# A two-layer graph network on one core: clears, table stores and reloaded products are rearranged

## The chip, the cores and the metric

The kernel runs on one core of a Trainium2 chip. The metric is the device time of one execution in microseconds (us). The core has five engines with queues of their own: PE (TensorE), DVE (VectorE), ACT (ScalarE), POOL (GpSimd) and SP (SyncE), which here only issues DMAs.

## The reference, cut to what matters

```python
# 6250 nodes with 96 features, 200000 edges sorted by dst, 17 attributes per edge
h = relu(layernorm(x))
w = relu(edge_attr @ W1.T + b1) @ W2.T + b2          # one row of 96 per edge
agg = segment_sum(w * h[src], dst)                   # layer 0: products summed by target node
x = x + relu(h @ Ws.T + bs + agg @ Wn.T + bn)
h = relu(layernorm(x))
out = segment_sum(h[src] @ W + b, dst)               # layer 1: sums over the same edges
deg = clip(segment_sum(1, dst), 1)
return x + out / deg
```

## The kernel before, in words

The 6250 nodes are 49 tiles of 128 (`TILES`), handled as 7 blocks of 7 tiles (`BLOCKS`, `Q`). The edges are 196 groups of 1024 (`GROUPS`), taken from the highest target node down, in four slots (`S`).

**Normalisation.** For each block, VectorE takes the mean and subtracts it (`center`, L1180 to L1184), GpSimd squares the result (L720), VectorE sums the squares and turns them into a variance (`normal_stage`, L1190, L1192), ScalarE takes the root (`root_of`, L777), VectorE the reciprocal (`normal_end`, L1197), and ScalarE multiplies and clips (`normal_of`, seven instructions per block at L802). SyncE then stores the block to `node_table` in DRAM (L517). VectorE runs block t's `center`, then block t-1's `normal_stage`, then block t-2's `normal_end`. After each square GpSimd clears a part of the two arrays of sums, `acc_rows[0]` (6464 columns) and `acc_rows[1]` (6560 columns), in eight memsets (`clear_part`, L715). Ahead of table store 5 SyncE waits for `w1_ready` and issues the store of the split weights (L514), four stores of split edge attributes (L504) and a load (L508).

**The loop over edge groups.** GpSimd waits once for all seven table stores (`table_out`) and then fetches the source rows of every edge with one indirect DMA per 128 edges (L736), 1563 in all, eight per group. It may begin group g+4 once VectorE has multiplied group g (`msg_done`, L1491), since there are four buffers. PE makes the edge weights (L970, L979) and sums the products by target (`aggregate`, L1001); VectorE builds the one-hot matrices (L1262) and adds the sums (L1433). SyncE walks over the same groups and issues each group's loads in order; in its group 1 it also issues `bounds()` (L587 on).

**Layer 1 by counts.** While the loop runs, PE also counts edges between source and target nodes (L992), ScalarE evicts the counts to one of two stages (`stages`, L848), and each of 34 *turns* of counts is written to `counts_dram` (`keep`, L855). A turn's counts are multiplied with the finished features of layer 1 (`apply`, L1014: two products of one matmul per tile for each *piece* of tiles), then folded, and merged into the sums (L1391, L1398, L1037, L1408). Features of a block are finished in the loop for blocks 6 to 1 (`UPDATE`) and for block 0 after it (`update_products` into `w_ps`, then the VectorE steps L1437 to L1473, whose end is counted by `dve_up`). Between them block 0's features are stored (L546), and VectorE waits for that store before L1451.

Pieces are of three kinds. 28 pieces use the tiles whose features are ready when their turn closes (`EVENTS`, straight from the stage). `AGAIN` = 19 pieces are loaded again from `counts_dram` into a half of a buffer (`halves`, L561 on) and applied in the loop from slot 134 on, one every two groups where no other piece is. The rest are 37 `LATE` pieces after the loop, loaded through a ring of eight buffers (L552): three of 21 tiles that do not need block 0 (turns 1, 2, 3), and then for every turn one piece with all tiles below those done, 434 tiles together, which needs block 0. Together the late pieces have 497 tiles, that is 994 matmuls. Turn 33 is the last to close; its piece of 42 tiles has slot 194, so PE runs its two products behind the aggregates of groups 194 and 195.

After the last merge the sums are multiplied by W (L1161), divided, added to x and stored.

Of the kernel before, what the change touches and what calls it, by code (L numbers as in the profile page):

```python
# [9 lines left out]
ALU = mybir.AluOpType  # L10
# [49 lines left out]
AGAIN = 19  # L60
# [80 lines left out]
LEFT = [(t, TILES - EARLY[t] - n * HALF_TILES) for n in range(2) for t in range(TURNS) if TILES - EARLY[t] - (n + 1) * HALF_TILES >= Q]  # L141
EVENTS = [Event(t, TILES - EARLY[t], TILES, CLOSE[t] + 1) for t in range(TURNS) if EARLY[t]]
TAKEN = {e.slot + m for e in EVENTS for m in range(CHUNKS)}
AT = READY[1] + 1
for n in range(AGAIN):
    while AT in TAKEN or AT + 1 in TAKEN:
        AT += 1
    t, hi = LEFT[n]
    EVENTS.append(Event(t, hi - HALF_TILES, hi, AT, n))
    AT += CHUNKS  # L150
# [4 lines left out]
LATE = []  # L155
for t, hi in LEFT[AGAIN:]:
    LATE.append((t, hi - HALF_TILES, hi))
    REST[t] = hi - HALF_TILES
# [7 lines left out]
assert all(0 < hi - lo <= HALF_TILES for _, lo, hi in LATE) and AT < GROUPS - 4  # L166
# [19 lines left out]
def gnn_program(nc, x, src_ids, src_cols, dst_ids, dst_flat, edge_flat, w1b, w2t, b2, wst, bs, wnt, bn, w, b, out):  # L186
# [12 lines left out]
    with ExitStack() as ctx:  # L199
# [181 lines left out]
        acc_ready = sem("acc_ready")  # L381
        trans_done = sem("trans_done")
# [99 lines left out]
        def _(sp):  # L482
# [65 lines left out]
            def load_counts(r):  # L548

                t, lo, hi = LATE[r]  # L550
# [4 lines left out]
            def load_again(e):  # L555
# [6 lines left out]
                sp.dma_start(halves[e.again % 2].rearrange("p t n -> p (t n)"),  # L562
                             counts_dram[e.turn, :, e.lo * CW:e.hi * CW]).then_inc(again_in[e.again % 2], 16)
# [37 lines left out]
            for g in range(GROUPS):  # L601
# [19 lines left out]
                if g == 1:  # L621
                    bounds()
# [21 lines left out]
            store_block(BLOCKS - 1, ORDER[-1])  # L644
            for r in range(RING, len(LATE)):
                sp.wait_ge(applied, JOBS + CHUNKS * (r - RING + 1))
# [8 lines left out]
            with sp.If(wide > 0):  # L655
                for u in range(RING):
                    sp.wait_ge(counts_in[u], 16 * len(range(u, len(LATE), RING)))
# [38 lines left out]
        def _(pool):  # L696
# [5 lines left out]
                               pattern=[[-1, P]], channel_multiplier=1).then_inc(pool_consts, 1)  # L702
            pool.iota(iota16[:, :], [[1, HALF]], base=0, channel_multiplier=0,
# [4 lines left out]
            pool.memset(gat[0], 0.0).then_inc(acc_ready, 1)  # L708
            pool.memset(xb[:, :, :], 0.0).then_inc(acc_ready, 1)

            def clear_part(n):

                rows, part = acc_rows[n % 2], (W + NPAD + W) // 4
                width = rows.shape[1]
                pool.memset(rows[:, n // 2 * part:width if n // 2 == 3 else (n // 2 + 1) * part], 0.0).then_inc(acc_ready, 1)  # L715

            for it in range(BLOCKS):
# [3 lines left out]
                clear_part(it)  # L721
# [5 lines left out]
            clear_part(BLOCKS)  # L727
# [3 lines left out]
            pool.wait_ge(acc_ready, 10)  # L731
# [42 lines left out]
        def _(act):  # L774
# [40 lines left out]
            normal_of(BLOCKS - 1)  # L815

# [123 lines left out]
        def _(pe):  # L940
# [141 lines left out]
            def late_apply(r, m):  # L1082
                t, lo, hi = LATE[r]
                job = JOBS + CHUNKS * r + m
                if m == 0:
                    pe.wait_ge(counts_in[r % RING], 16 * (r // RING + 1))
# [6 lines left out]
                apply(job, banks[(2 * r + m) % len(banks)], ring[r % RING], (lo, hi), m)  # L1093
# [75 lines left out]
        def _(dve):  # L1169
# [47 lines left out]
            for turn in range(BLOCKS):  # L1217
# [6 lines left out]
                if turn == 5:  # L1224
                    dve.wait_ge(w1_step, 3)
# [481 lines left out]
```

## Time and profile before

| what | value |
|---|---|
| median of 3 runs | 2247.96 us (2247.07 to 2251.43) |
| the profiled execution | 2243.05 us |
| its span, first to last instruction | 2241.2 us |
| PE busy | 1917.7 us (86%) |
| VectorE busy | 1634.8 us (73%) |
| GpSimd busy | 1528.8 us (68%) |
| ScalarE busy | 932.4 us (42%) |

All durations further down are from the profiled execution, whose own time is 1.85 us above its span. In a row of the timeline the first number is the start from the span's beginning and the second the duration, both in us; "x7" is the number of instructions merged into the row, and the bracket tells how long the engine sat idle before it and what ended that. A duration counts from where the engine took the instruction up, so it contains time in which it was held.

### The profile page before, as it was taken

Reading aid. Unit: us, or ns where it says so; the run is one execution under the profiler, and the core shown is the slowest. Engines: PE = TensorE matmul, PEld = TensorE weight load, DVE = VectorE, ACT = ScalarE, POOL = GpSimd, SP = SyncE. Lnnn points to the kernel's source line nnn. Section 1 sums busy time; section 2 is a strip of 40 time slices with the busy share of each in tenths; the row PEclk is TensorE's granted clock in tenths of the full one; section 3 lists DMA queues with packets and bytes.
Section 4 is the critical chain, followed back from the end, with each engine's and each line's share of the span. In section 5 each row is a group of like instructions: output and inputs, shape, how many; then the busy total and the mean of one; then the engine's idle time right before and its main releaser. Section 6 shows DMA issues by size and latency. Waiting matters only on the chain.

```text
span 2241.2 us, 44092 instructions
## 1 busy us (share of the span) xinstructions
PE 1917.7 (86%) x13883; PEld 1432.3 (64%) x13884; DVE 1634.8 (73%) x5009; ACT 932.4 (42%) x1611; POOL 1528.8 (68%) x1605
## 2 busy tenths in 40 slices
PE   0877989899899989888898888999998998768997
PEld 0765555566666666666666666776776777656776
DVE  7878878787787777776776668777677888764445
ACT  3213656666565555554455334333333343330001
POOL 5777777777777777777777777777777777772000
PEclk9966999999899999999989888999999999888997
DMA  5433655535444343343433433444444444334651
GB/s 142 125 92 74 199 181 175 183 114 157 119 113 145 110 137 101 88 116 89 107 83 81 105 80 101 130 121 136 115 121 129 122 127 122 104 112 145 244 183 44
DMA packets 175746, 278.55 MB, mean 124 GB/s; under 512 B 89063, under 2 KB 129303, under 8 KB 168266
## 3 DMA queue, kind: packets, MB, share of 16 engines
q1 hardware_dynamic: 120620, 140.18, 19.9%
q0 software_dynamic: 50016, 76.92, 16.4%
q10 hardware_dynamic: 4896, 58.72, 6.8%
q8 instruction: 118, 1.93, 0.4%
q14 instruction: 96, 0.79, 0.1%
HBM read 185.63 MB, written 90.04 MB: 123 GB/s over the span
## 4 chain that ended last, share of the span: by engine, by line
POOL 59%; issue 21%; PE 11%; DVE 5%; DMA 2%; POOLq 1%; DVEq 0%; ACT 0%; SPq 0%
POOL gat L736 58%; PE apply_ps L1014 2%; PE count_ps L1014 2%; DMA gat<-node_table,idx 2%; PE hid_ps L1014 2%; PE w_ps L979 1%; PE count_ps L992 1%; PE agg_ps L1037 1%; PE agg_ps L1001 1%; DMA idx<-src_ids 1%; PE count_ps L1161 1%; DVE stat L1192 1%; DVE h_all L1420 1%; DVE hot L1391 1%; DVE arena L1491 1%
## 5 line engine op out<-in xcount | busy, mean ns | idle before, releaser
L736 POOL DMA_INDIRECT gat<-node_table,idx x1563 | 1502.4, 961 | 487.3 <-issue 485.5
L848 ACT ACTIVATE stage_words<-count_ps 128x490 f32 (+6 forms) x1208 | 658.1, 545 | 886.2 <-PE count_ps L992 768.9
L979 PE MATMUL w_ps<-w2t_sb,arena 97*128 97x96 f32 x3136 | 487.2, 308 | 225.4 <-DVE arena L1491 223.4
L1420 DVE TENSOR_SCALAR h_all<-iota,num_now 128x490 f16<-128x490 f16 (+6 forms) x1568 | 621.6, 396 | 69.8 <-PE count_ps L992 62.5
L979 PEld LDWEIGHTS w_ps<-w2t_sb,arena 97*128 97x128 f32 x3136 | 461.5, 222 | 284.8 <-DVE arena L1491 262.9
L992 PE MATMUL count_ps<-h_all 128*128 128x490 f16 (+6 forms) x2416 | 576.7, 346 | 22.0 <-ACT stage_words L848 15.2
L1422 DVE TENSOR_SCALAR h_all<-iota,num_now 128x256 f16<-128x256 f16 (+1 forms) x1568 | 448.0, 286 | 0.0
L1491 DVE TENSOR_TENSOR arena<-w_ps,gat 128x768 f32<-128x768 f32 x196 | 186.9, 954 | 253.6 <-DMA gat<-node_table,idx 253.3
L992 PEld LDWEIGHTS count_ps<-h_all 128*128 128x128 f16 x2416 | 225.4, 108 | 216.9 <-issue 110.6
L1001 PEld LDWEIGHTS agg_ps<-hot,arena 128*96 128x96 f32 x3136 | 318.4, 177 | 22.7 <-issue 9.8
L1001 PE MATMUL agg_ps<-hot,arena 128*96 128x96 f32 x3136 | 323.2, 260 | 0.0
L783 ACT ACTIVATE arena<-hid_ps 96x1024 f32<-96x1024 f32 x196 | 199.3, 1017 | 107.6 <-PE hid_ps L970 103.7
L970 PE MATMUL hid_ps<-arena 54*96 54x512 bf16 x1176 | 192.5, 439 | 53.4 <-DMA arena<-edge_parts 53.4
L1014 PE MATMUL apply_ps<-parts_rows,stage_words 128*128 128x291 bf16 x1659 | 219.8, 288 | 0.0
L1014 PEld LDWEIGHTS apply_ps<-parts_rows,stage_words 128*128 128x128 f16 x1659 | 161.5, 97 | 52.5 <-issue 0.4
L1262 DVE TENSOR_TENSOR hot<-w_ps,rel 128x768 f32<-128x768 f32 x196 | 185.9, 949 | 6.9 <-PE w_ps L979 6.6
L970 PEld LDWEIGHTS hid_ps<-arena 54*96 54x96 bf16 x1176 | 62.4, 131 | 144.4 <-issue 129.4
L1391 DVE TENSOR_REDUCE merge_rows<-apply_ps 128x97 f32<-128x291 f32 x98 | 44.8, 457 | 99.2 <-PE apply_ps L1014 99.0
L1014 PE MATMUL apply_ps<-parts_rows,acc 128*128 128x291 bf16 x861 | 114.5, 287 | 0.0
L1014 PEld LDWEIGHTS apply_ps<-parts_rows,acc 128*128 128x128 f16 x861 | 83.4, 97 | 25.8
L1408 DVE TENSOR_TENSOR acc<-acc,agg_ps 97x128 f32 (+1 forms) x172 | 57.9, 337 | 37.6 <-issue 19.7
L932 ACT ACTIVATE stage_words<-acc 97x896 f32<-97x896 f32 x7 | 6.5, 947 | 164.8 <-DVEq L1654 154.0
(163 smaller groups left out, 1013.0 us busy)
## 6 DMA issues: line engine op xcount, KB each, us to landing
acc<-counts_dram SPq DMA_DIRECT2D x22, 1344.0 KB, 7.7
gat<-node_table,idx POOLq DMA_INDIRECT x1563
edge_parts<-arena SPq DMA_DIRECT2D x196, 108.0 KB
arena<-edge_parts SPq DMA_DIRECT2D x392, 54.0 KB
arena<-edge_flat SPq DMA_DIRECT2D x49, 288.0 KB
counts_dram<-stage_words ACTq DMA_DIRECT2D x5, 2688.0 KB
counts_dram<-stage_words ACTq DMA_DIRECT2D x4, 3136.0 KB
stage_words<-counts_dram SPq DMA_DIRECT2D x9, 1344.0 KB, 6.7
```

The costliest lines, as they stand in the source:

```text
L736: pool.indirect_dma_start(gat[s][:, j, :], None, table[0], bass.IndirectOffsetOnAxis(ap=idx[s][:, j:j + 1], axis=0)).then_inc(gat_in[s], 16)
L783: nc.scalar.activation(hid[0:D, :], hid_ps[0:D, :], ACT.Relu).then_inc(relu_done, 1)
L848: nc.scalar.activation(stages[t % 2][:, :, bass.ds(at_column + part * x.nodes, x.nodes)], count_ps[fill % BANKS][:, 0:x.keys].rearrange("p ...
L970: last = nc.tensor.matmul(hid_ps[0:D, half * HALF:(half + 1) * HALF], w1_rows[rows, k, :], ea[s][rows, :], start=(k == 0), stop=(k == K3 - 1))
L979: last = nc.tensor.matmul(w_ps[:, j, 0:D], hid[:, j * P:(j + 1) * P], w2t_sb[:, :], start=True, stop=True)
L992: last = nc.tensor.matmul(count_ps[fill % BANKS][:, 0:x.keys].rearrange("p (q r) -> p q r", q=Q), low_hot(v, tile, part * P, (part + 1) * ...
L1001: last = nc.tensor.matmul(agg_ps[0:D, 0:W], msg[g % 2][:, j, :], hot32[g % 2][:, j, :], start=(j == 0), stop=(j == J - 1))
L1014: last = nc.tensor.matmul(bank, counts[:, tile - lo, m * P:(m + 1) * P], parts1_rows[:, tile, 0:R * D1], start=(tile == lo), stop=(tile == ...
L1262: nc.vector.tensor_tensor(to, iota_ps.unsqueeze(1).to_broadcast(shape), rel[:, g, :].unsqueeze(2).unsqueeze(3).to_broadcast(shape), ALU.is ...
L1420: nc.vector.tensor_scalar(key_hot(v, tile, x), iota16[:, 0:x.keys].rearrange("p (q r) -> p q r", q=Q), now[:, 0, j:j + 1], None, ALU.is_equal)
L1422: last = nc.vector.tensor_scalar(low_hot(v, tile, 0, x.parts * P), iota16[:, 0:x.parts * P], now[:, 1, j:j + 1], None, ALU.is_equal)
L1491: nc.vector.tensor_tensor(msg[g % 2], w_ps[:, :, 0:D], gat[s], ALU.mult).then_inc(msg_done, 1)
```

## The change

1. The eight `clear_part` memsets between GpSimd's squares are gone. GpSimd clears 3200 columns of `acc_rows[1]` before the normalisation; VectorE clears `acc_rows[0]` and the other 3360 columns of `acc_rows[1]` after its bounds, and `xb` in `clear_stage1`, where `load_block` now waits for it.
2. The seven table stores come first on SyncE's queue; the wait for `w1_ready`, the weight store, the four edge stores and the load stand behind them. VectorE's third part of the weights and of the edges (`edge_third(0)`) moves from turn 5 to behind the normalisation.
3. The last block is multiplied and clipped by one VectorE instruction instead of seven of ScalarE.
4. `bounds()` is issued in SyncE's group 0 instead of 1.
5. `AGAIN` is 21. The pieces of the first turns are cut in another way, but all in all the loop still has 1169 tiles and the late part 497. The two added reloads are of 21 tiles each; the last slot of a reload is 186 instead of 182. Turn 33's piece of 42 tiles leaves the loop and is the first late piece, taken from its stage without a load (`STAGED`). The late list is then: this one, one of 21 tiles (turn 17) that does not need block 0, and the same 34 pieces with 434 tiles as before.
6. Block 0's features are stored ahead of the loads into stage 1, which wait until the staged piece is applied.

```diff
-AGAIN = 19
+AGAIN = 21
...
+STAGED = (TURNS - 1, TILES - EARLY[-1], TILES)
+EVENTS = [Event(t, TILES - EARLY[t], TILES, CLOSE[t] + 1) for t in range(TURNS - 1) if EARLY[t]]
...
+LATE = [STAGED]
...
             for it in range(BLOCKS):
                 sp.wait_ge(normal_done, it + 1)
-                if it == 5:
-                    sp.wait_ge(w1_ready, 1)
-                    sp.dma_start(w1_parts, w1_split[:, :, :]).then_inc(w1_out, 16)
-                    store_edges(0)
-                    load_edges(1)
                 sp.dma_start(nodes(table[0][it * Q * P:(it + 1) * Q * P, :]), h_sb[:, it * Q:(it + 1) * Q, 0:D]).then_inc(table_out, 16)
...
+            sp.wait_ge(w1_ready, 1)
+            sp.dma_start(w1_parts, w1_split[:, :, :]).then_inc(w1_out, 16)
+            store_edges(0)
+            load_edges(1)
             sp.wait_ge(w1_out, 16)
             load_w1_rows()
...
                 if n == 0:
                     sp.wait_ge(root_out, 16 * BLOCKS)
+                    sp.wait_ge(xb_zeroed, 1)
...
-                sp.wait_ge(applied, early_jobs(TURNS - 2 + u))
+                sp.wait_ge(applied, early_jobs(TURNS - 2) if u == 0 else JOBS + CHUNKS)
...
-                if g == 1:
+                if g == 0:
                     bounds()
...
+            store_block(BLOCKS - 1, ORDER[-1])
             stage_done_with(1)
...
+            pool.memset(gat[0], 0.0).then_inc(acc_ready, 1)
+            pool.memset(acc_rows[1][:, 0:CLEARED], 0.0).then_inc(acc_ready, 1)
...
             for it in range(BLOCKS):
...
                 pool.tensor_tensor(xc[:, it * Q:(it + 1) * Q, :], rows, rows, ALU.mult).then_inc(squared, 1)
-                clear_part(it)
...
-            normal_of(BLOCKS - 1)
...
+                counts = ring[(r - 1) % RING] if r > 0 else stages[t % 2][:, lo:hi, :]
...
-                if turn == 5:
-                    dve.wait_ge(w1_step, 3)
-                    nc.vector.tensor_tensor(w1_split[:, 2, :], w1b_sb, w1_split[:, 1, :], ALU.subtract).then_inc(w1_ready, 1)
-                    edge_third(0)
...
+            dve.wait_ge(dve_norm, BLOCKS)
+            dve.wait_ge(normal_done, BLOCKS - 1)
+            h = h_sb[:, (BLOCKS - 1) * Q:TILES, 0:D]
+            nc.vector.scalar_tensor_tensor(h, h, 0.0, stat[:, 3, (BLOCKS - 1) * Q:TILES].unsqueeze(2).to_broadcast([P, Q, D]),
+                                           ALU.max, ALU.mult).then_inc(normal_done, 1)
+            dve.wait_ge(w1_step, 3)
+            nc.vector.tensor_tensor(w1_split[:, 2, :], w1b_sb, w1_split[:, 1, :], ALU.subtract).then_inc(w1_ready, 1)
+            edge_third(0)
...
+            nc.vector.memset(acc_rows[0], 0.0).then_inc(acc_ready, 1)
+            nc.vector.memset(acc_rows[1][:, CLEARED:FRONT + NPAD + CW], 0.0).then_inc(acc_ready, 1)
             dve.wait_ge(weights_in, 128)
             nc.vector.tensor_tensor(wst_sb[D:D1, :], wst_sb[D:D1, :], wnt_sb[D:D1, :], ALU.add).then_inc(dve_consts, 1)
```

## Rows read from the trace of the kernel before

**Rows 1.** The page: costliest group of GpSimd (busy, mean ns, idle before).

```profile
L736 POOL DMA_INDIRECT gat<-node_table,idx x1563 | 1502.4, 961 | 487.3 <-issue 485.5
```

**Rows 2.** Timeline: GpSimd's first and last gather, and VectorE's last product.

```profile
53.17 1.12 POOL L736 DMA_INDIRECT gat<-node_table,idx  x1 [11.19 <-issue]
...
2030.70 0.94 POOL L736 DMA_INDIRECT gat<-node_table,idx  x1 [0.30 <-issue]
...
2033.18 0.96 DVE L1491 TENSOR_TENSOR arena<-w_ps,gat 128x768 f32<-128x768 f32 x1 [4.73 <-DMA gat<-node_table,idx]
```

**Rows 3.** Timeline: product of group 14, and the first gather of group 18.

```profile
212.93 0.94 DVE L1491 TENSOR_TENSOR arena<-w_ps,gat 128x768 f32<-128x768 f32 x1
...
233.15 0.95 POOL L736 DMA_INDIRECT gat<-node_table,idx  x1 [0.30 <-issue]
```

**Rows 4.** Timeline of the normalisation: block 0's scale, edge rest, block 5's turn, block 6.

```profile
5.59 0.17 DVE L1182 TENSOR_SCALAR stat<-stat 128x7 f32<-128x7 f32 x1
...
19.82 1.27 POOL L726 TENSOR_TENSOR arena<-arena 128x576 f32<-128x576 f32 x1 [2.46 <-ACT arena L789]
...
26.70 0.86 DVE L1184 TENSOR_TENSOR h_all<-stage_words,stat 128x672 f32<-128x672 f32 x1
27.48 0.85 DVE L1190 TENSOR_REDUCE stat<-stage_words 128x7 f32<-128x672 f32 x1
27.64 1.31 POOL L720 TENSOR_TENSOR stage_words<-h_all 128x672 f32<-128x672 f32 x1 [1.26 <-DVE h_all L1184]
28.36 2.00 DVE L1192 TENSOR_SCALAR stat<-stat 128x7 f32<-128x7 f32 x1
28.89 1.45 POOL L715 MEMSET acc<- 128x1616 f32 x1
...
35.00 0.86 DVE L1184 TENSOR_TENSOR h_all<-stage_words,stat 128x672 f32<-128x672 f32 x1
```

**Rows 5.** Timeline: ScalarE's last two blocks, SyncE's stores around them.

```profile
42.21 3.81 ACT L802 ACTIVATE h_all<-h_all,stat 128x96 f32<-128x96 f32 x14
44.19 0.29 SPq L514 DMA_DIRECT2D w_parts<-merge_rows  x1
46.85 1.05 SPq L517 DMA_DIRECT2D node_table<-h_all  x2
```

**Rows 6.** Tile node_table: its DMAs, issue to landing.

```profile
DMA to landing us min/median/max: 2.7/2.7/5.0
```

**Rows 7.** Timeline: a VectorE clear of 6272 columns and a gather under it.

```profile
176.54 5.29 DVE L1378 MEMSET stage_words<- 128x6272 f32 x1 [1.25 <-issue]
178.16 0.94 POOL L736 DMA_INDIRECT gat<-node_table,idx  x1 [0.30 <-issue]
```

**Rows 8.** Timeline of PE from the loop's end to the first piece needing block 0.

```profile
2027.25 2.77 PE L1001 MATMUL agg_ps<-hot,arena 128*96 128x96 f32 x16
2029.81 6.30 PE L1014 MATMUL apply_ps<-parts_rows,stage_words 128*128 128x291 bf16 x42
...
2037.31 5.42 PE L1014 MATMUL apply_ps<-parts_rows,stage_words 128*128 128x291 bf16 x42
2042.56 1.70 PE L1008 MATMUL w_ps<-wnt_sb,acc 96*128 96x96 f32 x14
...
2056.69 1.49 PE L1037 MATMUL agg_ps<-hot 128*97 128x128 f32 x4 [3.95 <-DVE hot L1398]
2057.97 4.92 PE L1014 MATMUL count_ps<-parts_rows,stage_words 128*128 128x291 bf16 x21
...
2068.58 1.04 PE L1014 MATMUL hid_ps<-parts_rows,acc 128*128 128x291 bf16 x7
```

**Rows 9.** Windows: stretch, length, busy by engine, PE's granted clock, DMA share, GB/s.

```profile
2024.20:2029.80 5.60, 5.58 (x32) 5.58 (x33) 1.08 (x2) 0.00 (x0) 4.11 (x5) 0.55 0.36 102
...
2070.00:2208.60 138.60, 131.16 (x999) 99.97 (x996) 72.63 (x240) 0.00 (x0) 0.00 (x0) 1.00 0.49 180
```

**Rows 10.** Timeline: VectorE's last step for block 0.

```profile
2058.24 0.86 DVE L1473 TENSOR_TENSOR parts_rows<-rb,parts_rows 128x672 bf16<-128x672 f32 x1 [0.84 <-ACT parts_rows L872]
```

More of the change, by code:

```diff
@@ L140 @@
 HALF_TILES = 21
-LEFT = [(t, TILES - EARLY[t] - n * HALF_TILES) for n in range(2) for t in range(TURNS) if TILES - EARLY[t] - (n + 1) * HALF_TILES >= Q]
-EVENTS = [Event(t, TILES - EARLY[t], TILES, CLOSE[t] + 1) for t in range(TURNS) if EARLY[t]]
+CLEARED = 3200
+LEFT = []
+for t in range(TURNS):
+    hi = TILES - EARLY[t]
+    while hi - Q >= 2 * Q:
+        lo = max(hi - HALF_TILES, Q)
+        LEFT.append((t, lo, hi))
+        hi = lo
+LEFT.sort(key=lambda piece: piece[1] - piece[2])
+STAGED = (TURNS - 1, TILES - EARLY[-1], TILES)
+EVENTS = [Event(t, TILES - EARLY[t], TILES, CLOSE[t] + 1) for t in range(TURNS - 1) if EARLY[t]]
 TAKEN = {e.slot + m for e in EVENTS for m in range(CHUNKS)}
@@ L147 @@
         AT += 1
-    t, hi = LEFT[n]
-    EVENTS.append(Event(t, hi - HALF_TILES, hi, AT, n))
+    t, lo, hi = LEFT[n]
+    EVENTS.append(Event(t, lo, hi, AT, n))
     AT += CHUNKS
@@ L154 @@
 REST = [min(e.lo for e in EVENTS if e.turn == t) if any(e.turn == t for e in EVENTS) else TILES for t in range(TURNS)]
[L155 to L158, printed above, removed]
+REST[-1] = STAGED[1]
+LATE = [STAGED]
+for t, lo, hi in LEFT[AGAIN:]:
+    if hi <= HALF_TILES:
+        continue
+    LATE.append((t, lo, hi))
+    REST[t] = lo
 LATE += [(t, 0, REST[t]) for t in range(TURNS)]
@@ L165 @@
 assert all(UPDATE[k] not in (e.slot + 1, e.slot + 2) for k in UPDATE for e in EVENTS)
-assert all(0 < hi - lo <= HALF_TILES for _, lo, hi in LATE) and AT < GROUPS - 4
+assert all(0 < hi - lo <= HALF_TILES for _, lo, hi in LATE[1:]) and AT < GROUPS - 4
 assert all(b.slot >= a.slot + CHUNKS for a, b in zip(EVENTS, EVENTS[1:]))
@@ L381, in gnn_program @@
         acc_ready = sem("acc_ready")
+        xb_zeroed = sem("xb_zeroed")
         trans_done = sem("trans_done")
@@ L548, in load_counts @@
             def load_counts(r):
-                t, lo, hi = LATE[r]
+                t, lo, hi = LATE[r + 1]
                 sp.wait_ge(counts_out[t % 2], 16 * (t // 2 + 1))
@@ L643, in _ @@
                 load_counts(r)
-            store_block(BLOCKS - 1, ORDER[-1])
-            for r in range(RING, len(LATE)):
-                sp.wait_ge(applied, JOBS + CHUNKS * (r - RING + 1))
+            for r in range(RING, len(LATE) - 1):
+                sp.wait_ge(applied, JOBS + CHUNKS * (r - RING + 2))
                 load_counts(r)
@@ L656, in _ @@
                 for u in range(RING):
[L657 removed]
+                    sp.wait_ge(counts_in[u], 16 * len(range(u, len(LATE) - 1, RING)))
                 sp.wait_ge(x_fin_in, 16)
@@ L706, in _ @@
                       allow_small_or_imprecise_dtypes=True).then_inc(pool_consts, 1)
[L708 to L715, printed above, removed]
             for it in range(BLOCKS):
@@ L730, in _ @@
                           allow_small_or_imprecise_dtypes=True).then_inc(unit_consts, 1)
-            pool.wait_ge(acc_ready, 10)
+            pool.wait_ge(acc_ready, 2)
             pool.wait_ge(table_out, 16 * BLOCKS)
@@ L1084, in late_apply @@
                 job = JOBS + CHUNKS * r + m
-                if m == 0:
-                    pe.wait_ge(counts_in[r % RING], 16 * (r // RING + 1))
+                if r > 0 and m == 0:
+                    pe.wait_ge(counts_in[(r - 1) % RING], 16 * ((r - 1) // RING + 1))
                 if lo == 0:
@@ L1092, in late_apply @@
                     pe.wait_ge(count_copied, FILL0[GROUPS])
-                apply(job, banks[(2 * r + m) % len(banks)], ring[r % RING], (lo, hi), m)
+                counts = ring[(r - 1) % RING] if r > 0 else stages[t % 2][:, lo:hi, :]
+                apply(job, banks[(2 * r + m) % len(banks)], counts, (lo, hi), m)
             pe.wait_ge(added, GROUPS)
@@ L1477, in _ @@
             edge_third(1)
-            dve.wait_ge(acc_ready, 10)
+            dve.wait_ge(acc_ready, 4)
             for g in range(GROUPS + 1):
```

4 lines of the change are left out of this document (2 added, 2 removed).

## The prediction, made before the changed kernel ran

> **What bounds the kernel now.** I began with the page's costliest groups. GpSimd's gathers are 1563 instructions of 0.96 us, and of their 487.3 us of idle time 485.5 us are put down to issue, so nothing that the trace knows made them wait [rows 1]. The timeline of GpSimd agrees: the first gather starts at 53.17, the last ends at 2031.64, and (2030.70 - 53.17) / 1562 = 1.266 us a gather holds from end to end [rows 2]. A group of eight takes 10.1 us. What could stop them is the wait for the product of group g-4. I set the end of each VectorE product against the first gather that it releases: over the 192 pairs of the loop the smallest reserve is group 14's, 233.15 - 213.87 = 19.3 us [rows 3]. So PE (86% busy) and VectorE run behind GpSimd with 19 us to spare, and the execution is three stretches in a row: 53.2 us until the first gather, 1978.5 us of gathers, and 209.6 us from the last gather's end to the end. The change can win only in the first and the third, and can lose in the second once it costs a group more than 19 us.
>
> **The start: squares without clears.** Block 5's turn shows the rhythm [rows 4]. The centre ends at 27.56; GpSimd squares from 27.64 to 28.95 and then clears until 30.34; VectorE's small scale of L1192 is taken up at 28.36 and ends at 30.36, when the clear ends. The same kind of instruction took 0.17 us alone at block 0. So it is held by the square and by the clear queued behind it, and the clear costs each turn about 1.4 us, and twice that at block 6, where two are queued. Without clears a turn is: 0.1 + 1.31 for the square, 0.05 for the held scale, 0.1 for the reciprocal, then reduce 0.85, scale 0.2, centre 0.87, in sum 3.5 us. From a first centre that ends at 5.76 + 0.04 + 0.86 = 6.7 (plus 0.3, as GpSimd's early clear of 3200 columns, at 1.45 us per 1616 some 2.9 us, pushes its two iotas to about 5.9), centres end at about 7.0, 9.3, 12.8, 16.3. Then GpSimd's rest of the edges, 1.27 us behind ScalarE, stands ahead of block 3's square as before; it costs that turn 1 to 2 us, depending on whether VectorE's scale gets in ahead of it. Block 4 centres at 20.3 to 21.5, block 5 at 23.8 to 25.0, block 6 at 27.3 to 28.5, say 27.9, where before it was 35.86. Part of that 8 us is the edge and weight work that leaves turn 5.
>
> From block 6's centre: scale of block 5's variance at +1.5, ScalarE's root and seven instructions for block 4 (half of 3.81, 1.9 us [rows 5]) end at +3.6, root and block 5 at +5.8, and VectorE's one instruction for block 6 (about a centre's 0.86 us) at +6.7, 34.6. ScalarE took 1.9 us more for that block. Before, it ended at 46.02 and the last two stores were issued from 46.85 on, behind six DMAs that took 44.19 to 46.85. Now the last store is issued at 34.7.
>
> From that issue to the first gather it was 53.17 - 47.4 = 5.8 us. A table store lands 2.7 us after its issue as a rule and 5.0 at most [rows 6]; the last two shared the DMA engines with the edge stores. That leaves 0.8 us for GpSimd to start. Behind the new stores come the same DMAs, not ahead; I take 2.7 + 0.4 for store 5's remainder + 0.8 = 3.9. First gather at 38.7, a gain of **14.5 us**. With a landing of 5.0 and the late turn it is 41, with all going well 37: 12 to 16.
>
> **What the start pushes back.** VectorE now clears 6464 + 3360 = 9824 columns after its bounds, at 5.29 us per 6272 that is 8.3 us [rows 7], and PE, which waits for the constants behind these clears, starts about 3.6 us earlier than before rather than 14.5. `w1_parts`, the edge stores and `bounds()` with its two waits come after the table stores. I count the first product some 9 us earlier than before, GpSimd 14.5 earlier, so the reserve of the first groups falls by 5 to 6 us out of at least 19.3. It costs nothing; if that cover were gone, each us would be a us. The same cover hides `xb`'s clear (672 columns, 0.6 us) and its wait on SyncE, behind which only loads of groups 18 and later stand: VectorE reaches that clear at the end of group 13.
>
> A gather under the 5.29 us clear took 0.94 us like the others [rows 7], so I cost VectorE's clears at nothing for GpSimd. The bounds are 0 and 8.3 us, the row lies at 0. The Trainium skill ("SBUF — State Buffer", Who interferes with whom) says that a VectorE instruction in a mode that uses the shared port pair shuts GpSimd out for its whole length, and with it the writing of DMA descriptors. By that rule, if the clears ran in such a mode, the start would win 6.2 instead of 14.5 us; by the row of the 5.29 us clear they don't.
>
> **The loop.** Two more reloads are 4 x 21 matmuls at 5.42 / 42 = 0.129 us [rows 8], 10.8 us of PE spread over four groups, one fold and merge each, and two loads of 1344 KB on SyncE's queue. They lie in slots 184 and 186 under 19 us of reserve; groups 188 to 195 are left to catch up. Cost 0; bounds 0 and a few us at group 195, as it has no reserve: its product can end at the earliest 2.5 us after the last gather.
>
> **The tail.** T is the end of the last gather, 2031.64. Before: product at T+2.5; PE is then inside turn 33's first product of 42 tiles until T+4.2, aggregate of group 195 (about 1.5), the second product until about T+10.8, block 0's products until T+12.6, first late product and the second piece's first until T+21.1, a 3.95 us wait for VectorE (block 0's steps stand ahead of its selection), and 21 matmuls in 4.92 where 2.7 is usual [rows 8]. The first piece that needs block 0 starts at 2068.58, T+36.9.
>
> After: product at T+2.5; aggregate of group 195 right behind it, but PE has idled 4 us, and the aggregate of group 194 in a stretch whose granted clock was 0.55 of full speed (1.2 and 2.4 GHz are its two levels) took 2.77 us [rows 8, 9], so it ends at T+5.2; add 0.4; block 0's products, 1.70 before, about 2.5 at the lower level, T+8.1; the staged piece 84 x 0.129 = 10.8 plus 0.9 at the lower level, as 42 matmuls took 6.30 instead of 5.42 from such a start, T+19.8; 42 matmuls of the other early piece 5.4 and a merge 0.6, T+25.8. VectorE's steps from block 0's products to the last third took 2059.10 - 2044.26 = 14.8 us [rows 8, 10], so T+22.9: ready before PE asks, and the selection 2.5 us earlier, so the wait of 3.95 is gone. The first piece that needs block 0 starts at T+25.5 to 25.8: a gain of **11.3 us**. What is late next is VectorE's chain, by 2.9 us; if the store of block 0 took that much longer it would begin to count. Bounds: 8 (chain late by 3) to 12.5 (no lower level at all).
>
> The 34 pieces from there are the same 434 tiles at the same order. PE was busy 131.16 of 138.60 us there at full granted clock [rows 9]; the ring is filled one piece further ahead, so it costs nothing.
>
> **Sum.** 2241.2 - 14.5 - 11.3 = 2215.4 span, 2217.3 with the 1.85 us around it. The profiled execution is 4.9 us below the median of the runs shown; taken from that median, 2247.96 - 25.8 = **2222**.
>
> **The rivals.**
> (a) *The clears hold GpSimd*: 8.3 us of the start are given back, 2230. For it: VectorE's scale was held by GpSimd's clear, so the two do exclude one another in some forms. Against it: the gather under the clear of 5.29 us. By the Trainium skill's rule named above it would be so; the trace agrees only for the small scale, not for the clear.
> (b) *ScalarE or the DMA paces the start*: the start wins 4 to 8 us instead of 14.5, 2228 to 2233. For it: ScalarE stands ahead of the last block with 3.9 us of work; against it: it idled while VectorE was held.
> (c) *Lower clock in the tail, slower than before*: PE now idles before its 994 late matmuls. At the lower level one took 4.92 / 21 = 0.234 instead of 0.129 us [rows 8]. From 25.8 / 0.105 = 246 matmuls at that level on the kernel is slower, and all 994 would give 2326. For it: a granted clock of 0.55 before the loop's end; against it: after the same idle of 4 us it was back after 21 matmuls, and then 1.00 for 138 us [rows 9].
> (d) *The gain does not pass through the loop*: PE or the first groups become the bound and take it back, 2237 (tail alone), from 19.3 us of lag on. Past that point the tail's gain goes too. For it: PE is 86% busy and gets four more products; against it: the reserves.
>
> **How the numbers follow.** The forecast has 0.77 (2218 to 2228); (a) 0.06, (b) 0.06, (d) 0.04, (c) 0.03, better than the forecast's band 0.04. Bounds of the parts: 12 + 8 = 20 gives 2228, 16 + 12.5 gives 2219.5. Another chip or a slightly other pace of 1563 gathers (0.1% is 2 us) widens it to 2215, and (a) and the better part of (b) up to 2234 are taken in. 0.2%, 4.5 us, is what a measurement can tell here: the forecast, what is better, (a), (b) and half of (d) are faster, 0.95; the other half of (d) within, 0.02; (c) slower, 0.03.
>
> **What would show it.** The first gather near 38.7 and L1192 near 1.5 us or less after each centre; gathers at 1.266 us with no wait; the last one's end at about 2017; PE's aggregate of group 195 within 3 us of the product; no PE wait before the first merge of the tail; 25 to 26 us from the last gather to the first 7-tile piece. Wrong would be a first gather after 42, gathers of over 1 us in the first 15 us, or a granted clock below 1 after the first late piece.

## The result, and the profile after

The changed kernel takes 2224.64 us (median of 4 runs, 2223.74 to 2226.98) against 2247.52 us of the kernel before (4 runs). The ratio is 0.9897, 95% interval 0.988 to 0.9914: 19 to 27 us faster. In a later comparison it was 2222.36 against 2246.55, ratio 0.9892 (0.9876 to 0.9909), and in a third 2220.11 against 2244.05, ratio 0.989 (0.9868 to 0.9913). The forecast was 25.8 us less, 2222.

Three stretches of the profiled executions, worked out from the first gather's start, the last gather's end and the span:

| | before | predicted | after |
|---|---|---|---|
| until the first gather | 53.17 | 38.7 | 37.38 |
| gathers, start of first to end of last | 1978.47 | 1978.5 | 1986.65 |
| from the last gather to the end | 209.56 | 198.3 | 198.37 |
| span | 2241.2 | 2215.4 | 2222.4 |

The first and the third stretch gave 15.8 + 11.2 = 27.0 us. The second, which was to stay as it was, is 8.2 us longer in this pair of profiles, more than the medians can hold: they say 22.9. The experiments begin there.

The page after, GpSimd's costliest group (busy, mean ns, idle before), answers to [rows 1]:

```profile
L742 POOL DMA_INDIRECT gat<-node_table,idx x1563 | 1510.2, 966 | 484.3 <-issue 480.7
```

It is the bound as before, with 966 instead of 961 ns a gather. The timeline of the kernel after (start, duration, engine), answering to [rows 2] and [rows 4]:

```profile
14.58 0.86 DVE L1189 TENSOR_TENSOR h_all<-stage_words,stat 128x672 f32<-128x672 f32 x1
...
16.24 0.17 DVE L1197 TENSOR_SCALAR stat<-stat 128x7 f32<-128x7 f32 x1
16.27 1.27 POOL L733 TENSOR_TENSOR arena<-arena 128x576 f32<-128x576 f32 x1 [2.46 <-ACT arena L795]
17.51 1.30 POOL L728 TENSOR_TENSOR stage_words<-h_all 128x672 f32<-128x672 f32 x1
17.61 1.92 DVE L1189 TENSOR_TENSOR h_all<-stage_words,stat 128x672 f32<-128x672 f32 x1
...
22.00 0.86 DVE L1189 TENSOR_TENSOR h_all<-stage_words,stat 128x672 f32<-128x672 f32 x1
...
25.34 0.86 DVE L1189 TENSOR_TENSOR h_all<-stage_words,stat 128x672 f32<-128x672 f32 x1
26.11 0.85 DVE L1195 TENSOR_REDUCE stat<-stage_words 128x7 f32<-128x672 f32 x1
26.27 1.31 POOL L728 TENSOR_TENSOR stage_words<-h_all 128x672 f32<-128x672 f32 x1 [2.03 <-DVE h_all L1189]
26.99 0.61 DVE L1197 TENSOR_SCALAR stat<-stat 128x7 f32<-128x7 f32 x1
...
31.77 0.86 DVE L1235 SCALAR_TENSOR_TENSOR h_all<-h_all,stat 128x672 f32<-128x672 f32 x1 [1.73 <-ACT h_all L808]
...
37.38 1.12 POOL L742 DMA_INDIRECT gat<-node_table,idx  x1 [7.92 <-issue]
...
2023.08 0.95 POOL L742 DMA_INDIRECT gat<-node_table,idx  x1 [0.30 <-issue]
...
2025.62 0.96 DVE L1503 TENSOR_TENSOR arena<-w_ps,gat 128x768 f32<-128x768 f32 x1 [5.44 <-DMA gat<-node_table,idx]
```

VectorE's scale lasts 0.61 us where it lasted 2.00 [rows 4]: it is held by the rest of the square and no longer by the clear. A turn is 3.34 us from centre to centre (22.00 to 25.34). VectorE got its scale in at 16.24, 0.03 us ahead of GpSimd's edge work, the better of the two orders that the prediction named; then the next centre, which reads two operands from the state buffer, was held by block 3's square (17.51 to 18.81) and took 1.92 instead of 0.86. Block 6's centre ends at 26.20 instead of 35.86, the last block's scaling at 32.63.

The tail, timeline of PE of the kernel after, answering to [rows 8] (T, the last gather's end, is 2024.03):

```profile
2026.79 2.88 PE L1005 MATMUL agg_ps<-hot,arena 128*96 128x96 f32 x16 [5.22 <-DVE acc L1445]
2030.20 3.31 PE L1012 MATMUL w_ps<-wnt_sb,acc 96*128 96x96 f32 x14 [0.53 <-DVE acc L1445]
2033.30 6.20 PE L1018 MATMUL apply_ps<-parts_rows,stage_words 128*128 128x291 bf16 x42
2039.34 8.04 PE L1018 MATMUL hid_ps<-parts_rows,stage_words 128*128 128x291 bf16 x63
2047.22 0.76 PE L1041 MATMUL agg_ps<-hot 128*97 128x128 f32 x4
2047.81 3.66 PE L1018 MATMUL count_ps<-parts_rows,stage_words 128*128 128x291 bf16 x28
```

No wait stands between the products of block 0 and the late pieces. The x28 row is the last 21 matmuls of the early piece and the first 7 of the first piece that needs block 0, which starts at 2047.81 + 21 x 0.125 = 2050.4, T+26.4, where it was T+36.9. The clock of the same stretch, windows of the kernel after (stretch, length, busy of PE, weight load, VectorE, ScalarE, GpSimd, then PE's granted clock, DMA share, GB/s), answering to [rows 9]:

```profile
2024.00:2034.00 10.00, 6.68 (x33) 6.18 (x34) 1.76 (x4) 0.00 (x0) 0.02 (x1) 0.53 0.36 123
2034.00:2044.00 10.00, 10.00 (x78) 7.61 (x77) 5.63 (x11) 1.74 (x3) 0.00 (x0) 0.96 0.26 102
2064.00:2184.00 120.00, 117.13 (x901) 90.19 (x900) 61.57 (x202) 0.00 (x0) 0.00 (x0) 1.00 0.48 171
```

### The profile page after: what moved, and what is told of

The parts are those of the page before. It is cut to its first block, busy times and chain, and to the rows that moved or that the text cites. A ratio compares the mean times of both kernels' runs of the same rounds, so it can differ in the third digit from the quotient of the medians.

```text
span 2222.4 us, 44086 instructions
## 1 busy us (share of the span) xinstructions
PE 1902.6 (86%) x13883; PEld 1421.5 (64%) x13884; DVE 1635.2 (74%) x5013; ACT 931.6 (42%) x1604; POOL 1527.7 (69%) x1597
## 3 DMA queue, kind: packets, MB, share of 16 engines
q0 software_dynamic: 50016, 76.92, 15.8%
## 4 chain that ended last, share of the span: by engine, by line
POOL 59%; issue 21%; PE 9%; DVE 6%; DMA 2%; POOLq 1%; ACT 0%; DVEq 0%; SPq 0%; ACTq 0%
POOL gat L742 59%; PE hid_ps L1018 2%; PE count_ps L1018 2%; DMA gat<-node_table,idx 1%; PE apply_ps L1018 1%; PE w_ps L983 1%; PE count_ps L996 1%; PE agg_ps L1041 1%; DVE h_all L1432 1%; PE count_ps L1166 1%; PE agg_ps L1005 1%; DVE acc L1420 1%; DVE hot L1403 0%; DVE arena L1503 0%; DVE h_all L1434 0%
## 5 line engine op out<-in xcount | busy, mean ns | idle before, releaser
L742 POOL DMA_INDIRECT gat<-node_table,idx x1563 | 1510.2, 966 | 484.3 <-issue 480.7
L983 PEld LDWEIGHTS w_ps<-w2t_sb,arena 97*128 97x128 f32 x3136 | 456.6, 219 | 289.2 <-DVE arena L1503 267.6
L974 PE MATMUL hid_ps<-arena 54*96 54x512 bf16 x1176 | 187.4, 429 | 49.9 <-DVE wst_sb L1255 49.9
L1018 PE MATMUL apply_ps<-parts_rows,stage_words 128*128 128x291 bf16 x1582 | 209.4, 287 | 0.0
L1018 PEld LDWEIGHTS apply_ps<-parts_rows,stage_words 128*128 128x128 f16 x1582 | 153.8, 97 | 49.9
L1018 PE MATMUL apply_ps<-parts_rows,acc 128*128 128x291 bf16 x938 | 124.8, 287 | 0.0
L1018 PEld LDWEIGHTS apply_ps<-parts_rows,acc 128*128 128x128 f16 x938 | 90.8, 97 | 27.7
```

The source lines that it names most:

```text
L742: pool.indirect_dma_start(gat[s][:, j, :], None, table[0], bass.IndirectOffsetOnAxis(ap=idx[s][:, j:j + 1], axis=0)).then_inc(gat_in[s], 16)
L974: last = nc.tensor.matmul(hid_ps[0:D, half * HALF:(half + 1) * HALF], w1_rows[rows, k, :], ea[s][rows, :], start=(k == 0), stop=(k == K3 - 1))
L983: last = nc.tensor.matmul(w_ps[:, j, 0:D], hid[:, j * P:(j + 1) * P], w2t_sb[:, :], start=True, stop=True)
L1018: last = nc.tensor.matmul(bank, counts[:, tile - lo, m * P:(m + 1) * P], parts1_rows[:, tile, 0:R * D1], start=(tile == lo), stop=(tile == ...
```

## The experiments

Each kernel left a profile. Read from it are the first gather's start, the gathers' length (start of the first to end of the last) and the tail (from there to the end of the span), and the sum of the first 142 intervals between gathers, which is the first 184 to 189 us of them. Each ratio is to the kernel before as it was timed beside that kernel. Where one run is noted, the kernel before had 2244.62 us beside it (clears_only, order_only, again21_only, staged_only; also one run) or 2246.23 (copy_under); a time of one run scatters by more than most of these steps, so these five are read by their stretches.

| kernel | first gather | gathers | first 142 intervals | tail | time, and ratio to before |
|---|---|---|---|---|---|
| before | 53.17 | 1978.47 | 183.8 | 209.56 | 2247.52 |
| before_again | 53.09 | 1987.70 | 185.2 | 210.51 | 2247.15, 1.0002 (0.9993 to 1.001) |
| after | 37.38 | 1986.65 | 185.7 | 198.37 | 2224.64, 0.9897 (0.988 to 0.9914) |
| after_again | 37.35 | 1988.31 | 187.0 | 196.14 | 2222.36, 0.9892 (0.9876 to 0.9909) |
| after_third | 37.35 | 1987.38 | 186.7 | 196.17 | 2220.11, 0.989 (0.9868 to 0.9913) |
| start_only | 37.35 | 1986.28 | 186.5 | 208.87 | 2233.67, 0.9938 (0.9923 to 0.9953) |
| tail_only | 52.92 | 1980.36 | 185.6 | 196.52 | 2234.93, 0.995 (0.9936 to 0.9964) |
| clears_only | 43.84 | 1981.18 | 185.8 | 206.88 | 2233.80, one run |
| order_only | 45.19 | 1986.50 | 185.5 | 207.41 | 2240.92, one run |
| again21_only | 52.87 | 1984.61 | 184.9 | 201.72 | 2240.95, one run |
| staged_only | 37.37 | 1984.30 | 187.0 | 208.03 | 2231.53, one run |
| again22 | 37.41 | 1981.47 | 186.1 | 197.72 | 2220.67, 0.9888 (0.9872 to 0.9905) |
| thirds_first | 37.39 | 1983.29 | 185.5 | 195.32 | 2220.50, 0.9899 (0.9879 to 0.9919) |
| copy_under | 37.36 | 1990.79 | 188.6 | 196.15 | 2226.18, one run |

### Both kernels once more: is the loop slower, or was it chance?

Unchanged copies of the two kernels.

> The kernel before, unchanged, for a second profile of it. The gathers of its first profile ran from first start to last start in 1977.5 us, those of the changed kernel in 1985.7, 8.2 us longer, which the prediction did not have. Theory C (chance): the pace of the gathers varies by execution, and this profile lies anywhere from 1977 to 1987. Theory D (the change slows the loop): this one is again within 1.5 us of 1977.5. Both: first gather at 53.2, 209.6 us from the last gather's end to the end of the span.

> The changed kernel, unchanged, for a second profile. Theory C (chance): the gathers take anywhere from 1977 to 1987 us, without relation to the first profile. Theory D (the change slows the loop): within 1.5 us of 1985.7. Both: first gather at 37.4, 198.4 us from the last gather's end, and a time 23 us below the kernel before.

> The changed kernel once more, beside thirds_first and on its chip, for the difference between the two and as a third sample of the gathers' pace. Theory C (chance): gathers 1978 to 1990 us, time 2222 to 2225. Theory D (the change slows the loop by about 4 us): 1985 to 1988 again.

The kernel before ran its gathers in 1987.70 us this time, 9.2 us more than in its first profile. So a theory by which the change made the 8.2 us falls: the first profile of before was a quick one, as its own 2243.05 us against a median of 2247.96 said already. The interval from one gather to the next is 1.24 us in 249 of 1562 cases in the first profile of before and in 61 in the second; over those below 1.3 us the mean is 1.2497 and 1.2522, and 0.0025 x 1500 is 3.8 us. Either mean occurs with either kernel (after 1.2525, after_again 1.2500, start_only 1.2520, tail_only 1.2498). The other part is intervals of 1.3 us and more, 86 to 112 of them in a profile.

Pure chance isn't the whole answer. The seven profiles with the new start (copy_under left out) have 1981.5 to 1988.3 us, mean 1985.4; the four with the old start 1978.5 to 1987.7, mean 1982.8. These 2.6 us are less than profiles of one kernel differ by. But 1.5 of them lie in the first 142 intervals, where the two sets nearly part (183.8 to 185.6 against 185.5 to 187.0), and there the traces name causes. Timeline of the kernel after, VectorE and GpSimd:

```profile
40.42 5.45 DVE L1252 MEMSET acc<- 128x6464 f32 x1 [1.41 <-issue]
41.31 0.95 POOL L742 DMA_INDIRECT gat<-node_table,idx  x1 [0.30 <-issue]
...
49.69 0.98 DVE L1258 CAST parts_rows<-parts_rows 128x1568 f32<-128x1568 int32 x1
50.08 1.41 POOL L742 DMA_INDIRECT gat<-node_table,idx  x1 [0.31 <-issue]
...
51.30 1.79 DVE L1262 TENSOR_TENSOR rel<-parts_rows,merge_rows 128x1568 f16<-128x1568 f32 x1
51.79 2.12 POOL L742 DMA_INDIRECT gat<-node_table,idx  x1 [0.30 <-issue]
...
60.26 0.96 DVE L1288 TENSOR_TENSOR stage_words<-stage_words,parts_rows 1x784 f32<-1x784 f32 x1
60.48 1.57 POOL L742 DMA_INDIRECT gat<-node_table,idx  x1 [0.30 <-issue]
62.25 0.96 DVE L1290 TENSOR_TENSOR stage_words<-stage_words 1x783 f32<-1x783 int32 x1
62.36 1.68 POOL L742 DMA_INDIRECT gat<-node_table,idx  x1 [0.30 <-issue]
```

Each of these four long gathers began while the VectorE instruction shown ahead of it ran, and ended 0.82 or 0.83 us after that instruction's end. The usual gather takes 0.95. Only the cast at L1258 is new under the gathers: it ran before the first one in the kernel before, and costs 0.5 us in all seven profiles with the new start. The others ran under gathers before the change too. Timeline of the kernel before:

```profile
61.07 1.79 DVE L1251 TENSOR_TENSOR rel<-parts_rows,merge_rows 128x1568 f16<-128x1568 f32 x1
62.16 1.52 POOL L736 DMA_INDIRECT gat<-node_table,idx  x1 [0.30 <-issue]
...
68.98 0.94 POOL L736 DMA_INDIRECT gat<-node_table,idx  x1 [0.30 <-issue]
69.02 0.96 DVE L1277 TENSOR_TENSOR stage_words<-stage_words,parts_rows 1x784 f32<-1x784 f32 x1
...
71.00 0.96 DVE L1279 TENSOR_TENSOR stage_words<-stage_words 1x783 f32<-1x783 int32 x1
71.47 1.32 POOL L736 DMA_INDIRECT gat<-node_table,idx  x1 [0.30 <-issue]
```

The gather that began 0.04 us ahead of L1277 was not held; the one that began inside L1279 was. So the price depends on how the instruction and the gather meet. L1251 made its gather 0.6 to 1.5 us longer in the four profiles with the old start, and L1262, the same instruction, 1.2 in the seven with the new one. The short ones (L1287 to L1291 now) cost 1.4 us where they cost 0.4. Of the 1.5 us the cast has 0.5, and about 1 is where older work now meets the gathers. No run varied that meeting by itself.

### A copy under the gathers

```diff
-            nc.vector.memset(acc_rows[0], 0.0).then_inc(acc_ready, 1)
+            step(nc.vector.memset(acc_rows[0], 0.0))
+            nc.vector.tensor_copy(acc_rows[0], acc_rows[0]).then_inc(acc_ready, 1)
```

> The changed kernel with a copy of acc_rows[0] onto itself (6464 columns, f32) on VectorE behind its clear, under the first gathers. Theory L (a clear leaves GpSimd alone, a copy within the state buffer holds it): gathers under the two clears last 0.94 to 0.95 us, the one or two gathers under the copy, of 3.4 us, together 3 us longer, and the first 142 intervals sum to 189 to 190 us instead of 186 to 187. Rival N (VectorE never holds a gather for longer than 1 us): 186 to 187. First gather at 37.4.

Timeline of copy_under:

```profile
45.88 3.53 DVE L1253 COPY acc<-acc 128x6464 f32<-128x6464 f32 x1
46.27 3.94 POOL L742 DMA_INDIRECT gat<-node_table,idx  x1 [0.30 <-issue]
50.05 2.86 DVE L1254 MEMSET acc<- 128x3360 f32 x1 [0.65 <-issue]
50.52 0.94 POOL L742 DMA_INDIRECT gat<-node_table,idx  x1 [0.30 <-issue]
```

The gather under the copy lasted until 50.21, 0.8 us past the copy's end, 3.0 us more than its neighbours; the gathers under the two clears 0.94. The first 142 intervals sum to 188.6, 1.6 to 3.1 us above the kernels with the same start, a little under the 189 to 190 that theory L expected, since the three gathers behind, under the cast and its neighbours, took 1.31, 0.99 and 1.52. Theory L holds: a clear by VectorE costs GpSimd nothing, and a copy of the same width held the gather that began under it to the copy's end. The Trainium skill ("SBUF — State Buffer", Who interferes with whom) lists `copy`, `cast` and `tensor_scalar` as the forms that can take the shared port pair, and the trace agrees with it for the copy (3.94 us), and the clear of 5.45 us does not take it.

### One half of the change at a time

start_only keeps the old pieces:

```diff
-AGAIN = 21
+AGAIN = 19
...
-EVENTS = [Event(t, TILES - EARLY[t], TILES, CLOSE[t] + 1) for t in range(TURNS - 1) if EARLY[t]]
+EVENTS = [Event(t, TILES - EARLY[t], TILES, CLOSE[t] + 1) for t in range(TURNS) if EARLY[t]]
```

tail_only has the new pieces and keeps the old start (clears by GpSimd between its squares, the six DMAs ahead of table store 5).

> Only the parts of the change ahead of and around the start: clears, table stores first, the last block on VectorE, bounds in group 0. AGAIN stays 19 and turn 33's piece stays in the loop. Both theories: first gather at 37.4 and a tail of 209.6. Theory C: 15.8 us faster than before, 2232. Theory D1 (the clears and preparations under the first gathers slow the loop): 11 to 12 us faster, 2236, and gathers of 1985 us. Theory D2 (the reloads slow the loop): 15.8 us faster, gathers as in the kernel before.

> Only the parts of the change in the pieces: 21 reloads, turn 33's piece from its stage after the loop, the stores' and loads' order at the end. The start is the old one. Both theories: first gather at 53.2 and a tail of 198.4. Theories C and D1: 11.2 us faster than before, 2236. Theory D2: 7 us faster, 2240.5, and gathers some 4 us longer than in the kernel before.

By their ratios the start alone is worth 13.9 us (10.6 to 17.3) and the tail alone 11.2 (8.1 to 14.4), in sum 25.1, the whole change beside them 24.3 (20.4 to 27.9). The halves add up, as they must if GpSimd's gathers stand between them. The tail alone met its expectation of 2236 and 198.4 (2234.93 and 196.5). The start alone lies between theory C (15.8) and D1 (11 to 12), where 15.8 - 1.5 = 14.3 would put it. The interval doesn't decide between them; what speaks for the 1.5 us is the rows above.

### Parts of the start

clears_only moves the clears and nothing else:

```diff
                 pool.tensor_tensor(xc[:, it * Q:(it + 1) * Q, :], rows, rows, ALU.mult).then_inc(squared, 1)
-                clear_part(it)
...
+            nc.vector.memset(acc_rows[0], 0.0).then_inc(acc_ready, 1)
+            nc.vector.memset(acc_rows[1][:, CLEARED:FRONT + NPAD + CW], 0.0).then_inc(acc_ready, 1)
```

order_only moves the six DMAs and VectorE's last part of weights and edges:

```diff
-                if it == 5:
-                    sp.wait_ge(w1_ready, 1)
...
+            sp.wait_ge(w1_ready, 1)
+            sp.dma_start(w1_parts, w1_split[:, :, :]).then_inc(w1_out, 16)
+            store_edges(0)
+            load_edges(1)
```

> The kernel before with only the clears moved off the normalisation (GpSimd's 3200 columns ahead of it, VectorE's 9824 behind its bounds, xb later). Read from its profile by stages. Theory S (the start is the sum that the prediction made, clears at 1.4 us a turn): first gather near 41.7 instead of 53.1, since the six DMAs still stand ahead of the last two stores. Rival O (the order of the stores is what counts, ScalarE paces the blocks): first gather not below 48. Tail 209 to 210.5 by both.

> The kernel before with only the table stores ahead of the weight and edge DMAs, and VectorE's last part of weights and edges behind the normalisation. The eight clears stay between GpSimd's squares, the last block stays with ScalarE. Theory S: first gather near 46.3, 6.8 us earlier than before, as block 6 no longer waits for the weights. Rival O: near 40.

The first gathers are at 43.84 and 45.19 us, 9.3 and 8.0 earlier than before; together 17.3, while the whole start has 15.8 with the last block on VectorE added. So the parts overlap by 1.5 us at least; the last block by itself was not tried. Rival O (not below 48 with the clears alone, near 40 with the order alone) falls in both; theory S was 2.1 us too early for the clears and 1.1 us too late for the order. The tails, which neither edit touches, are 206.9 and 207.4 instead of the 209 to 210.5 expected. The first 42 matmuls behind the aggregate of group 194 took 5.42 and 5.80 us there, and 6.30 in the first profile of before, and the granted clock in the first 2 us of them was 1.00 and 0.81, and 0.54 before. That is part of this difference.

### Parts of the tail

again21_only is one line of the kernel before, staged_only one line of the changed kernel:

```diff
-AGAIN = 19
+AGAIN = 21
```

```diff
-AGAIN = 21
+AGAIN = 19
```

> The kernel before with AGAIN 21 and nothing else: two pieces of 21 tiles more in the loop, the late part falls from 497 to 455 tiles, and turn 33's piece stays between the aggregates of groups 194 and 195. Theory P (PE's work in the tail falls by 84 matmuls, but only one piece is left to cover block 0's features): the first piece that needs block 0 starts when VectorE's chain is done, 27 to 28.5 us after the last gather's end instead of 36.9, tail 200.5 to 202. Rival W (only the work counts): tail 197.5 to 198.5, like the changed kernel's. The loop's gathers are as long as before by both, within their own spread of 1977 to 1987.

> The changed kernel with AGAIN 19: turn 33's piece is the first late piece, but the late part has 539 tiles. Its start is the changed kernel's. Theory P: the tail has the work of before, 84 matmuls more than in the changed kernel and two folds and merges; the stall of 3.95 us is gone, but PE begins at the lower clock: first piece that needs block 0 at 38 to 39 us after the last gather, tail 208.5 to 210.5. Rival G (putting off turn 33's piece is itself the gain, since block 0's features start 4.5 us earlier): tail 202 to 205.

Timeline of PE of again21_only, last early piece and first piece that needs block 0:

```profile
2052.26 2.79 PE L1014 MATMUL hid_ps<-parts_rows,stage_words 128*128 128x291 bf16 x21
2065.41 1.86 PE L1014 MATMUL hid_ps<-parts_rows,stage_words 128*128 128x291 bf16 x7 [10.36 <-issue]
```

84 matmuls less in the tail, and a 10.36 us wait in their place: T+27.9, tail 201.7, as theory P had it (200.5 to 202), not the 198 of work alone. staged_only has no wait but all the work: first piece that needs block 0 at 2057.44, T+35.8, tail 208.0 (P: T+38 to T+39 and 208.5 to 210.5, G: 202 to 205). That is near P and a little better than its range. So neither part is the gain by itself. The reloads take 84 matmuls out; the staged piece, put behind block 0's products, covers VectorE's chain, which they would uncover.

### One reload more, and the chain shortened

again22 sets `AGAIN` to 22 in the changed kernel. thirds_first does too, and reorders VectorE:

```diff
-AGAIN = 21
+AGAIN = 22
...
             normals(n)
-            fold(JOBS + 1, 1, banks[1])
-            select_nodes(len(EVENTS), LATE[0][0], 1)
             rests(n, k)
             thirds(n, k)
+            fold(JOBS + 1, 1, banks[1])
+            select_nodes(len(EVENTS), LATE[0][0], 1)
+            dve.wait_ge(selected, len(EVENTS) + 1)
```

> The changed kernel with AGAIN 22: the one early late piece besides the staged one goes into the loop as well (slot 188), 476 tiles are late. Theory P: after the staged piece PE has nothing until VectorE's chain for block 0 is done, 24.3 us after the last gather in the changed kernel's profile, so the tail falls by 2 us at most instead of by the 6 us of work, and 0 if PE falls to its lower clock in the wait: 2220.5 to 2222.5. Rival W (only the work counts): 6 us faster than the changed kernel, 2216.5. Loop as before by both.

> AGAIN 22 as in the kernel again22, and on VectorE the last two steps of block 0 ahead of the second fold of the staged piece and its selection, which waited for PE. Theory P (in again22 PE's wait of 3.7 us is for VectorE's chain): the chain ends 2.3 us earlier, the first piece that needs block 0 starts 23 to 24 us after the last gather instead of 25.7, tail 195 to 196 instead of 197.7, 2218.5. Rival M (PE waits for the store of block 0 or for something else in front of the chain's end): no change against again22.

Timeline of PE of again22:

```profile
2035.43 5.42 PE L1018 MATMUL hid_ps<-parts_rows,stage_words 128*128 128x291 bf16 x42
2044.56 1.04 PE L1018 MATMUL hid_ps<-parts_rows,stage_words 128*128 128x291 bf16 x7 [3.71 <-issue]
```

and of thirds_first:

```profile
2036.63 5.41 PE L1018 MATMUL hid_ps<-parts_rows,stage_words 128*128 128x291 bf16 x42
2043.89 1.04 PE L1018 MATMUL hid_ps<-parts_rows,stage_words 128*128 128x291 bf16 x7 [1.85 <-issue]
```

With one piece less PE waits 3.71 us, and the tail is 197.7, within the changed kernel's 196.1 to 198.4: theory P, against W's 6 us. With VectorE's last two steps ahead of the fold, the wait halves and the piece starts at T+23.2 instead of T+25.7, tail 195.3: the chain was what PE waited for. PE's clock rose late in both of these profiles, as in the first one of the changed kernel (block 0's products took 3.30 to 3.31 us in all three). Set beside that profile alone, the tails are 198.4, 197.7 and 195.3. In the time neither shows: 2220.67 and 2220.50, beside 2220.11 for the changed kernel in the run with thirds_first. 1 to 3 us in a tail can't be told from the gathers' own spread. No version beats the changed kernel by more than that.

## Why the prediction was right, point by point

**The bound.** Right: in the profile after too, 480.7 of the gathers' 484.3 us of idle time are issue, and a start moved by 15.8 us moved everything behind it. The smallest reserve is now 14.2 us at group 2 (its product ends at 80.54, the gather it releases starts at 94.72). The first groups were to lose 5 to 6 us of reserve: groups 0 and 1 lost 5, but group 2 lost 8.5, from 22.7. It cost nothing.

**The turn.** Predicted 3.5 us, measured 3.34. Block 6's centre at 27.9, measured 26.20; scaling done at 34.6, measured 32.63. The prediction took the middle of two orders at the edge work, and the better one came. But 26.20 is 1.1 us ahead of the better order's 27.3 as well. Most of that, 0.9 us, was there by block 3, whose centre ended at 15.44 instead of 16.3: the first centre ended at 6.53 instead of 7.0, and the turns were shorter. Past the edge work, block 4's centre came 4.1 us after block 3's, as the better order had it (4.0).

**From the last store to the first gather.** Predicted 3.9 us, measured 37.38 - 32.66 = 4.7. This term was mis-sized: the last store's landing was put at 2.7 + 0.4 = 3.1 us and took 3.9. SyncE's queue in the kernel after, and then in order_only:

```profile
31.69 0.36 SPq L527 DMA_DIRECT2D node_table<-h_all  x1
32.66 0.36 SPq L527 DMA_DIRECT2D node_table<-h_all  x1
33.06 0.71 SPq L535 DMA_DIRECT2D w_parts<-merge_rows  x1
33.82 2.27 SPq L519 DMA_DIRECT2D edge_parts<-arena  x4
```

```profile
39.72 0.36 SPq L512 DMA_DIRECT2D node_table<-h_all  x1
41.57 0.36 SPq L512 DMA_DIRECT2D node_table<-h_all  x1
41.98 0.48 SPq L520 DMA_DIRECT2D w_parts<-merge_rows  x1
42.50 2.06 SPq L504 DMA_DIRECT2D edge_parts<-arena  x4
```

In order_only the last store landed in 2.8 us although the weight and edge stores follow it just as closely, so these are not what makes it long. What differs is the table store ahead, 0.97 us earlier in the one and 1.85 in the other; that this is the cause is likely, but no run shows it alone. The early scaling (2.0 us) and the late landing (0.8) left 1.3 us: 38.7 against 37.38.

**VectorE's clears.** Right at zero; rival (a) falls by the rows above and by copy_under. The rule that it leaned on speaks of instructions in a mode that uses the shared port pair, and the gathers of 0.94 to 0.95 us under the clears show that a clear is not one of them here. But the step looked only at what was added, the clears. What it left out is work that was already there: the cast that slid under the gathers (0.5 us), and the two-input instructions that now meet them less well (about 1 us). That is the one loss of the change that the runs show.

**The loop.** Two reloads more cost nothing that can be seen (tail_only: gathers 1980.4 us, again21_only 1984.6, within the 1978.5 to 1987.7 of the kernel before). The prediction widened the range by 0.1% for the pace; the pace moves by 9 us between two profiles of one kernel, more than four times that.

**The tail.** Predicted 11.3 us; the profiles of after and before give 11.2, and over the five profiles with each tail (before, before_again, start_only, clears_only, order_only: mean 208.65; after, after_again, after_third, tail_only, copy_under: 196.67) it is 12.0. The steps came in the order that was foretold: the aggregate at the lower clock (2.88 us), no wait for VectorE, the wait of 3.95 gone, the rest of the tail unchanged. One term had a size that neither profile shows: block 0's products, put at about 2.5 us, took 3.31 in the first profile and 1.80 in the second. The clock's part was left to one value, and it has two. Timeline of PE of after_again, from the same point:

```profile
2031.78 1.80 PE L1012 MATMUL w_ps<-wnt_sb,acc 96*128 96x96 f32 x14 [0.53 <-DVE acc L1445]
2033.42 5.42 PE L1018 MATMUL apply_ps<-parts_rows,stage_words 128*128 128x291 bf16 x42
```

Block 0's products and the first 42 matmuls take 1.80 and 5.42 here, 3.31 and 6.20 in the first profile: the granted clock during the products was 1.00 in the one and 0.50 in the other, 2.3 us of the tail. The first piece that needs block 0 starts at T+24.1 here and at T+26.4 in the first profile, on both sides of the 25.5 to 25.8 that were forecast. In again22 and thirds_first the clock rose late too. VectorE's chain starts from the products, so it ended later there; PE reached the wait later by more (in again22 its next 42 matmuls took 7.44 us instead of 5.42), so the late clock does not lengthen the wait of 3.71 us.

**The sum.** 25.8 predicted against 22.9, 24.2 and 23.9 by the medians; it lies inside the intervals of all three comparisons. The start gave 1.3 us more than forecast and the gathers took about 1.5 back; the rest is not told from chance. Of rival (b) there is only the 1.73 us that VectorE waits for ScalarE's block 5 ahead of L1235, which the step had; against (c) the granted clock is 1.00 from T+40 to T+160; against (d) the gain went through the loop.

## What to carry to other kernels

When one engine issues without a pause for 90% of the time, cut the execution at its first and last instruction and sum the three stretches apart: edits of the first and the last add up, and the middle has to be compared by itself, over several profiles, as it scattered by 9 us between two profiles of one kernel here, nearly as much as each half gains. Work taken out of a tail pays only as long as something covers the next chain there; here the reloads and the piece moved behind block 0's products were worth 12.0 us together, and alone 6.9 and 0.6 (again21_only and staged_only against the mean of the old tails). An earlier start slides other engines' old work under the engine that starts: look through all of it for the forms that hold that engine (here a copy, a cast and element-wise operations on two inputs from the state buffer, but no clear), not only at what the change adds.

## What the runs showed of the hardware that I had not expected

GpSimd's indirect DMAs come at 1.2497 or 1.2522 us on average (those below 1.3 us), and both values occur with each of the two kernels: 3.8 us over 1563 of them. A VectorE copy of 3.53 us held a GpSimd gather for 3.0 us, while a VectorE clear of 5.45 us held none. A VectorE TENSOR_TENSOR with two inputs from the state buffer held one too: under 1.79 us of it a gather took 2.12 instead of 0.95. In the rows above a gather was held where it began inside the VectorE instruction, not where it began ahead of it, and ended 0.80 to 0.83 us behind it. After the last gather PE idles 4 to 5 us; whether the products behind it run at the lower or the full clock (granted clock 0.50 or 1.00; 3.31 or 1.80 us for 14 of them) was not the same in all executions: of the eight profiles with the staged piece in its new place, five had 1.80.
